# A ring of four instead of five for the scan's products, and two buffers for the tiles of gates

## The chip, the cores and the metric
One Trainium2 chip, one of its cores. The metric is the device time of one execution in microseconds (us). The kernel runs everything in fp32.

## The reference, cut to what matters
The input x is 32 samples of 128 channels x 64 x 22 positions (1408 tokens a sample). For each sample:

```
# layer 0: x = x + LN(fuse([mamba_f(gn(x)), mamba_b(gn(x)[reversed])]))
xz = x @ in_w.T; xi, z = split(xz); xc = silu(conv4(xi) + conv_b)     # 256 channels
dt, Bm, Cm = split(xc @ xproj_w.T); dt = softplus(dt @ dt_w.T + dt_b)
h = exp(dt * A) * h + (dt * u) * Bm        # 16 states a channel, along 22 positions
y = sum_s(h * Cm) + xc * D;  y * silu(z) @ out_w.T
# layer 1, tokens t of the sample:
e = exp(w2 . tanh(f_i + g_j + b1) + b2) * (j < i);  t = t + (e / sum e) @ ln(t)
probs = softmax(ln(t) @ router_w + router_b); top 2 of 8, normed
t = t + sum_e gate_e * (ln(t) @ expert_w[e] + expert_b[e])
```

The 22 positions are scanned in both directions (f and b), for 64 sequences a sample.

## The kernel before, in words
The 64 sequences of a sample are three chunks (22, 21, 21), so with two directions there are 6 units of up to 484 columns. A unit is 16 steps (NG); a step is 16 channels times 8 states on the 128 partitions, for both halves of the states (NSH = 2). Over 32 samples that is 3072 steps. The work of a step K:

- SP loads the step's rows of dt and dt*u from DRAM into RR, a ring of four (L738).
- ACT makes the decay, exp(dt * A), two activations into two PSUM banks (L889, tile ps); it waits until the product of step K-2 has read these banks.
- POOL makes the driving term dt*u*B into DBU, two buffers (L832).
- DVE scans, two instructions, in place in PSUM (L1209), and then multiplies by C into a slot of HC (L1219), which is called "con" in the table. HC has NHC = 5 slots; step K writes slot K modulo NHC and waits for the sum numbered (K - NHC) // QUAD.
- PE adds up four steps (QUAD = 4) at a time into one PSUM bank (L1033, called "add", sixteen matmul records each); the sum b needs product 4b+3. Every second sum is preceded by a product with D (L1027), and DVE multiplies the finished half of a unit with the gate z (L1231, "gate").

Beside the scan run the next unit's convolution and projections (PE L1045 and others, ACT TH, DT, SP; DVE XC, G), and of the sample itself or the one before: the layer norms (DVE st, mv, va, T), the attention, whose tanh on ACT (L947, THS) and sums on PE (L1081, L1095) are the largest share, and the experts.

The experts' part works in blocks of three or four tiles of 128 tokens, 352 tiles in all. The gates of a block are written to DRAM (hand_g, job "gs"), and for each tile SP loads them spread over all partitions into PR, 128 x 1024 numbers, 512 KB (L753, "gl"). POOL multiplies PR by the tokens X3T in place (L840, "gx"), PE sums over the eight experts (L1162 to L1165, "out"), and ACT copies the result (L998, "outc"). There is one PR, so the load of a tile waits until the "out" of the tile before is done. Before it the ranking of the experts uses PR as scratch (L1327, L817 to L820).

Each engine runs its instructions in an order written out beforehand. The function plan() makes a table of jobs: for each its engine, how long it is taken to be, when it is due (in steps) and what it follows. The function arrange() plays this table through: an engine that is free takes of its ready jobs the one due first; what follows on another engine is ready only after a hand-over time (lag), 0.15 or 0.2 us, and 2.0 us after a job of SP. The result is only the order on each engine; the waits are on semaphores, by counts. Two samples make one pass of the loop, and their orders repeat in all of its passes. The planned lengths that matter below: "exp" 0.58 each, "scan" 1.07 each, "con" 1.07, "add" 1.8 (2.75 every second one), "gl" 2.5, "gx" 2.4.

Of the kernel before, what the change touches and what calls it, by code (L numbers as in the profile page):

```python
# [13 lines left out]
P = 128  # L14
# [4 lines left out]
EXPERTS = 8  # L19
# [5 lines left out]
def hybrid_kernel(nc, x, in_wT, conv_wT, conv_b, xproj_w, xprojT, dt_wT, dt_b, Alog, Dp, out_w, fuseT,  # L25
# [13 lines left out]
    HALF = NG // H2  # L39
    UNITS = CH * DIRS  # L40
    RINGK = 4
    NHC = 5
    QUAD = 4
    PW = BANK
    SAMPLES = 2
# [2 lines left out]
    MAXT = max(len(b) for b in BLOCKS)  # L48
# [9 lines left out]
    with ctx:  # L58
        def sb(name, shape, dt=F32):
            return ctx.enter_context(nc.sbuf_tensor(name, shape, dt))  # L60

        def sem(name):
# [55 lines left out]
        YN = sb("YN", [P, PW])  # L118
        X3 = sb("X3", [P, PW])
        X3T = sb("X3T", [P, PW])  # L120
        PR = sb("PR", [P, EXPERTS, P])
        PT = sb("PT", [EXPERTS, PW])
        LG = sb("LG", [P, MAXT, EXPERTS])
        LP = sb("LP", [P, MAXT, EXPERTS])
# [9 lines left out]

        FT, XHT, OUT = OB, YN, X3
        cb, ones, lnb = w_dt[ROW1:ROW1 + 1, :, :], CP[ROW1:ROW1 + 1, :], lnb_[ROW1:ROW1 + 1, :]
        CMP, CMQ = (PR[:, :, :].rearrange("p a n -> p (a n)")[:, i * PW:i * PW + MAXT * EXPERTS * EXPERTS]
                    .rearrange("p (t e) -> p t e", e=EXPERTS) for i in range(2))
        hand = nc.dram_tensor("hand", [2, 2, H2 * P, CW], F32, kind="Internal").ap()
        hand_g = nc.dram_tensor("hand_g", [2, EXPERTS, PW], F32, kind="Internal").ap()  # L140
# [25 lines left out]
                      "ld_du1 ld_du2 ld_du3 st_bc ld_b0 ld_b1 ld_c0 ld_c1 dt_marked da_ready dbu_done scan_done hc_done y_sum g_done o_ps o_ev ow_ready p_link ge_done rank_done var_y rstd_y xt_ps t12_ev "  # L166
                      "var_t rstd_t xh_ready xht_ps xht_ev fr_ps fc_ev fc_ready gr_ps gr_ev th_att sc_mm exp_done mask_done "
                      "oo_done t2_done var_x rstd_x x3_ready x3t_ps x3t_ev lg_ps lg_ev lg_ready pexp pg_ready "
                      "pt_ps pt_ev st_g ld_g gx_done out_ps out_ev s_out").split()
        sm = {name: sem(name) for name in per_sample}  # L170
        (v_link, s_x, s_xb, gn_stats, gn_avg, gn_ev, gn_var, gn_rstd, xn_ready, x_ps, x_th, xc_ready, z_ps, z_th, z_ready,
         cp_ps, cp_ready, dt_ps, dt_in, e_done, sp_ready, dt_done, du_ready, st_dt, st_du, ld_dt0, ld_dt1, ld_dt2, ld_dt3, ld_du0,
         ld_du1, ld_du2, ld_du3, st_bc, ld_b0, ld_b1, ld_c0, ld_c1, dt_marked, da_ready, dbu_done, scan_done, hc_done, y_sum, g_done, o_ps, o_ev, ow_ready, p_link, ge_done, rank_done, var_y, rstd_y, xt_ps, t12_ev,
         var_t, rstd_t, xh_ready, xht_ps, xht_ev, fr_ps, fc_ev, fc_ready, gr_ps, gr_ev, th_att, sc_mm, exp_done, mask_done,
         oo_done, t2_done, var_x, rstd_x, x3_ready, x3t_ps, x3t_ev, lg_ps, lg_ev, lg_ready, pexp, pg_ready,
         pt_ps, pt_ev, st_g, ld_g, gx_done, out_ps, out_ev, s_out) = (sm[name] for name in per_sample)
        ld_dt, ld_du, ld_b, ld_c = (ld_dt0, ld_dt1, ld_dt2, ld_dt3), (ld_du0, ld_du1, ld_du2, ld_du3), (ld_b0, ld_b1), (ld_c0, ld_c1)
        nums = sorted(s.num for s in sm.values())
        assert nums == list(range(nums[0], nums[-1] + 1))
# [144 lines left out]
        def arrange(jobs):  # L324


            lag = {"pe": 0.2, "dve": 0.15, "act": 0.2, "pool": 0.15, "sp": 2.0}
            need = {k: len(set(j[3])) for k, j in jobs.items()}
            after = defaultdict(list)
            for k, j in jobs.items():  # L330
                for f in set(j[3]):
                    after[f].append(k)
            ready = {e: [] for e in lag}
            busy = {e: False for e in lag}
            order = {e: [] for e in lag}
# [12 lines left out]

            for k, j in jobs.items():
                if need[k] == 0:  # L350
                    put(ready[j[0]], (j[2], next(tick), k))
            now = 0.0
            while True:
                for e in lag:
                    if busy[e] or not ready[e]:
                        continue
                    skipped, chosen = [], None
                    while ready[e]:
                        entry = take_least(ready[e])
                        if jobs[entry[2]][4] is None or free_banks:  # L360
                            chosen = entry[2]
                            break
                        skipped.append(entry)
                    for entry in skipped:
                        put(ready[e], entry)
                    if chosen is None:
                        continue
                    _, us, _, _, frees = jobs[chosen]
                    order[e].append(chosen)
                    busy[e] = True  # L370
                    if frees is not None:
                        b = free_banks.pop(0)
                        bank_of[chosen] = b
                        before[chosen] = last_use.get(b)
                        last_use[b] = frees
                        holder[frees] = b
                    put(events, (now + us, next(tick), 0, e, chosen))
                if not events:
                    break
                now, _, what, e, k = take_least(events)  # L380
                if what == 0:
                    busy[e] = False
                    put(events, (now + lag[e], next(tick), 1, e, k))
                    for f in after[k]:
                        if jobs[f][0] == e and e != "sp":
                            need[f] -= 1
                            if need[f] == 0:
                                put(ready[e], (jobs[f][2], next(tick), f))
                else:
                    if k in holder:  # L390
                        free_banks.append(holder[k])
                    for f in after[k]:
                        if jobs[f][0] != e or e == "sp":
                            need[f] -= 1
                            if need[f] == 0:
                                put(ready[jobs[f][0]], (jobs[f][2], next(tick), f))
            assert sum(map(len, order.values())) == len(jobs), [k for k in jobs if need[k]][:9]
            return order, bank_of, before

        def body(n, S, prev, first=False):  # L400
# [88 lines left out]
            def plan():  # L489
# [146 lines left out]
                for m, b in enumerate(moes):  # L636
# [14 lines left out]
                    add(("ptc", m), "act", 0.6, at + 5, ("pt", m))  # L651
                    add(("gs", m), "sp", 1.0, at + 5.5, ("ptc", m))
                    for k in range(nt):
                        add(("gl", m, k), "sp", 2.5, at + 6 + 3.5 * k, ("gs", m), k and ("out", m, k - 1) or None, k and ("gl", m, k - 1) or None)
                        add(("gx", m, k), "pool", 2.4, at + 7 + 3.5 * k, ("gl", m, k), ("x3c", m))
                        add(("out", m, k), "pe", 2.8, at + 8 + 3.5 * k, ("gx", m, k), frees=("outc", m, k))
                        add(("outc", m, k), "act", 0.25, at + 8.5 + 3.5 * k, ("out", m, k))
                    add(("so", m), "sp", 0.8, at + 8.5 + 3.5 * nt, ("outc", m, nt - 1))
# [26 lines left out]
            with nc.Block() as block:  # L685
                @block.sync
                def _(sp):
                    for key in order["sp"]:
# [52 lines left out]
                        if what == "gs":  # L741
                            m = key[1]
                            a, L = cols(moes[m])
                            sp.wait_ge(pt_ev, m + 1)
                            if m >= 2:
                                sp.wait_ge(ld_g, 16 * moe_n[m - 1])
                            sp.dma_start(hand_g[m % 2, :, 0:L], PT[:, 0:L]).then_inc(st_g, 16)
                        if what == "gl":
                            _, m, k = key
                            sp.wait_ge(st_g, 16 * (m + 1))  # L750
                            if moe_n[m] + k:
                                sp.wait_ge(out_ps, moe_n[m] + k)
                            sp.dma_start(PR[:, :, :], hand_g[m % 2, :, k * P:(k + 1) * P].unsqueeze(0).broadcast_to([P, EXPERTS, P])  # L753
                                         ).then_inc(ld_g, 16)
                        if what == "so":
                            m = key[1]
                            b = moes[m]
# [16 lines left out]
                def _(pool):  # L774
# [8 lines left out]
                    for key in order["pool"]:  # L783
# [51 lines left out]
                        if what == "gx":  # L835
                            _, m, k = key
                            i = moe_n[m] + k
                            pool.wait_ge(ld_g, 16 * (i + 1))
                            pool.wait_ge(x3t_ev, m + 1)
                            pool.tensor_tensor(PR[:, :, :], PR[:, :, :], X3T[:, k * P:(k + 1) * P].unsqueeze(1).broadcast_to([P, EXPERTS, P]),  # L840
                                               ALU.mult).then_inc(gx_done, 1)
                        if what == "sp":
                            _, u, h = key
# [158 lines left out]
                def _(pe):  # L1002
# [12 lines left out]
                    for key in order["pe"]:  # L1015
# [137 lines left out]
                        if what == "out":  # L1153
                            _, m, k = key
                            t = BLOCKS[moes[m]][k]
                            A = claim(key)
                            pe.wait_ge(gx_done, moe_n[m] + k + 1)
                            pe.wait_ge(pt_ev, m + 1)
                            if (moe_s[m], t) in done_tile:
                                pe.wait_ge(t2_done, done_tile[moe_s[m], t] + 1)  # L1160
                            o = ps[:, A, 0:P]
                            pe.matmul(o, T12[:, t * P:(t + 1) * P], ident[:, :], start=True, stop=False)  # L1162
                            for e in range(EXPERTS):
                                pe.matmul(o, ew[:, e, :], PR[:, e, :], start=False, stop=False)  # L1164
                            pe.matmul(o, eb[:, :], PT[:, k * P:(k + 1) * P], start=False, stop=True).then_inc(out_ps, 1)  # L1165
                        if what in ("gm1", "gm2"):
                            A = claim(key)
# [259 lines left out]
```

## Time and profile before

| | |
|---|---|
| median of 3 runs | 14014.29 us (14000.14 to 14026.57) |
| the profiled execution | 13976.45 us, span 13974.7 us |
| busy: DVE / ACT / PE / POOL | 86% / 82% / 77% / 70% of the span |
| mean granted TensorE clock | 0.842 of full speed |
| DMA | 153 GB/s, queue q1 50.4% of 16 engines' span |
| steps of the scan | 3072 |

The span goes from the first to the last instruction of the core, and the run's own time is 1.8 us longer. Busy shares are over the whole span. The page's slices are even from the second to the last but one: there are no stages after one another, so all stretches in the middle look alike. PE is TensorE's matmuls, DVE VectorE, ACT ScalarE, POOL GpSimd, SP SyncE, which only issues DMAs here. Idle time is put down to what ended it.

### The profile page before, as it was taken

What the parts mean: (1) busy time and instruction counts of PE and PEld (TensorE: products, weight loads), DVE (VectorE), ACT (ScalarE), POOL (GpSimd) and SP (SyncE); (2) the same over time, 40 slices, a digit from 0 to 9 for tenths busy, and PEclk for the clock granted to TensorE, in tenths of its full rate; (3) what the DMA queues carried; (4) which work ended last, traced back from release to release, by engine and by line L of the source; (5) the groups of instructions that cost most, each with busy time, mean ns of one, the idle gap of its engine ahead of it and who ended that gap; (6) DMA issues with size and microseconds to landing.
All of it is one profiled execution on the core that took longest, in us unless ns stands there. A gap on an engine that the chain in (4) does not pass through costs nothing. (4 is left out here: it accounts for less than half of the span.)

```text
span 13974.7 us, 193328 instructions
## 1 busy us (share of the span) xinstructions
PE 10733.9 (77%) x58860; PEld 4796.3 (34%) x58860; DVE 11965.9 (86%) x15733; ACT 11447.8 (82%) x21393; POOL 9741.4 (70%) x6198
## 2 busy tenths in 40 slices
PE   4777787777777777877777777877777777777776
PEld 1233333333333333333333333333333333333333
DVE  7889888898988989888898888888889888898983
ACT  4888888888888888888888887888878888888886
POOL 5677767676766777767777677776677677777773
PEclk7888888888888888888888888888888888888887
DMA  4455555555555555555555555554555455555552
GB/s 139 152 154 159 157 153 157 155 156 156 156 154 157 154 153 163 154 154 159 152 160 154 156 158 150 158 152 153 156 153 157 151 153 153 158 154 154 159 156 69
DMA packets 1470461, 2133.60 MB, mean 153 GB/s; under 512 B 85555, under 2 KB 1447916, under 8 KB 1469294
## 3 DMA queue, kind: packets, MB, share of 16 engines
q1 hardware_dynamic: 1469294, 2120.00, 50.4%
q8 instruction: 493, 8.08, 0.3%
q14 instruction: 674, 5.52, 0.1%
HBM read 1898.05 MB, written 221.65 MB: 152 GB/s over the span
## 5 line engine op out<-in xcount | busy, mean ns | idle before, releaser
L832 POOL TENSOR_TENSOR DBU<-RR,BR 128x924 f32<-128x924 f32 (+1 forms) x3072 | 6708.8, 2190 | 2557.8 <-DVE ps L1209 2084.3
L1209 DVE TENSOR_TENSOR_SCAN ps<-ps,DBU 128x484 f32<-128x484 f32 (+1 forms) x6144 | 6714.1, 1127 | 889.0 <-ACT ps L889 446.9
L947 ACT ACTIVATE THS<-GR,FC 128x512 f32<-128x512 f32 (+6 forms) x10752 | 5754.6, 598 | 306.5 <-PE ps L1081 243.6
L889 ACT ACTIVATE ps<-RR,aneg 128x484 f32<-128x484 f32 (+1 forms) x6144 | 3803.2, 642 | 861.2 <-DVE HC L1219 678.1
L1219 DVE TENSOR_TENSOR HC<-ps,CR 128x924 f32<-128x924 f32 (+1 forms) x3072 | 3481.4, 1134 | 180.7 <-PE ps L1033 95.7
L1081 PE MATMUL ps<-THS,w2b 128*32 128x512 f32 (+8 forms) x21504 | 2563.8, 549 | 1369.1 <-ACT THS L947 1199.7
L1033 PE MATMUL ps<-HC,sel 128*32 128x484 f32 (+1 forms) x12288 | 1687.5, 670 | 199.0 <-DVE HC L1219 198.2
L1045 PE MATMUL ps<-XP,w_conv 128*128 128x462 f32 (+1 forms) x3088 | 1451.3, 615 | 82.0 <-PEq L1369 29.5
L1081 PEld LDWEIGHTS ps<-THS,w2b 128*32 128x32 f32 x21504 | 556.5, 115 | 2720.5 <-ACT THS L947 1732.3
L840 POOL TENSOR_TENSOR PR<-PR,X3T 128x1024 f32<-128x1024 f32 x352 | 830.6, 2360 | 790.9 <-DMA PR<-hand_g 753.5
L1045 PEld LDWEIGHTS ps<-XP,w_conv 128*128 128x128 f32 x3088 | 604.4, 205 | 909.2 <-issue 712.6
L1033 PEld LDWEIGHTS ps<-HC,sel 128*32 128x32 f32 x12288 | 431.2, 125 | 1335.2 <-issue 925.1
L1164 PE MATMUL ps<-PR,ew 128*128 128x128 f32 x5632 | 884.3, 324 | 0.0
L1164 PEld LDWEIGHTS ps<-PR,ew 128*128 128x128 f32 x5632 | 855.2, 240 | 0.0
L1095 PE MATMUL ps<-XH,EX 128*128 128x129 f32 x4224 | 626.8, 305 | 56.9 <-POOL EX L864 30.0
L1095 PEld LDWEIGHTS ps<-XH,EX 128*128 128x128 f32 x4224 | 565.4, 213 | 215.4 <-issue 89.8
L906 ACT ACTIVATE TH<-ps 128x462 f32<-128x462 f32 (+1 forms) x772 | 422.5, 547 | 217.1 <-PE ps L1046 135.4
L1027 PE MATMUL ps<-XC,diag 128*128 128x462 f32 (+1 forms) x768 | 572.9, 839 | 3.6 <-DVE G L1231 3.6
L1162 PE MATMUL ps<-ident,T 128*128 128x128 f32 x704 | 196.5, 367 | 463.8 <-issue 226.2
L1052 PE MATMUL ps<-XP,w_z 128*128 128x462 f32 (+1 forms) x772 | 465.6, 703 | 68.4 <-DVE T L1281 34.1
L955 ACT ACTIVATE EX<-ps,b2c 128x512 f32<-128x512 f32 (+3 forms) x672 | 392.8, 584 | 144.1 <-PE ps L1081 143.2
L1106 PE MATMUL ps<-w_fo,G 128*128 128x128 f32 x2816 | 398.6, 308 | 122.6 <-issue 83.3
(128 smaller groups left out, 10663.5 us busy)
## 6 DMA issues: line engine op xcount, KB each, us to landing
RR<-hand SPq DMA_DIRECT2D x4096, 231.0 KB
RR<-hand SPq DMA_DIRECT2D x2056, 242.0 KB
PR<-hand_g SPq DMA_DIRECT2D x352, 512.0 KB, 6.1
BR<-hand_bc SPq DMA_DIRECT2D x256, 231.0 KB
CR<-hand_bc SPq DMA_DIRECT2D x256, 231.0 KB
hand<-DT SPq DMA_DIRECT2D x128, 462.0 KB, 4.9
hand<-SP SPq DMA_DIRECT2D x128, 462.0 KB, 5.9
BR<-hand_bc SPq DMA_DIRECT2D x130, 242.0 KB
```

The costliest lines, as they stand in the source:

```text
L832: pool.tensor_tensor(DBU[:, K % 2, :, 0:w], RR[:, K // 2 % 2, 1, g % 2, 0:w].unsqueeze(1).broadcast_to([P, NSH, w]), BR[:, u % 2, :, 0:w], ...
L840: pool.tensor_tensor(PR[:, :, :], PR[:, :, :], X3T[:, k * P:(k + 1) * P].unsqueeze(1).broadcast_to([P, EXPERTS, P]), ALU.mult).then_inc(gx ...
L889: act.activation(ps[:, DA_BANK + K % 2 * NSH + j, 0:w], RR[:, K // 2 % 2, 0, g % 2, 0:w], ACT.Exp, scale=aneg[:, d, HALF * hb + 2 * t + pa ...
L947: act.activation(THS[:, t % RING, 0:width(p, q)], GR[:, start_of(p, q):edges(p)[1]], ACT.Tanh, bias=FC[:, 16 * kt + 4 * q + r:16 * kt + 4 ...
L1027: pe.matmul(ps[:, Y_BANK, 0:w], diag[:, d, h, :], XC[:, u % 2, h, 0:w], start=True, stop=False, skip_group_check=True)
L1033: last = pe.matmul(ps[32 * t:32 * t + 32, Y_BANK, 0:w], sel[:, par, :], HC[:, (QUAD * b + i) % NHC, j, 0:w], start=False, stop=(QUAD * r + ...
L1045: pe.matmul(o, w_conv[:, d, t, h * P:(h + 1) * P], taken(d, c, t), start=(t == 0), stop=False)
L1081: pe.matmul(ps[32 * q:32 * q + 32, S, at:at + L], w2b[:, r, :], THS[:, (t + q) % RING, 0:L], start=(r == 0), stop=(r == 3), skip_group_che ...
L1095: last = pe.matmul(ps[:, A, 0:P + 1], EX[:, at:at + P], XH[:, kt, :], start=(kt == 0), stop=(kt == it))
L1164: pe.matmul(o, ew[:, e, :], PR[:, e, :], start=False, stop=False)
L1209: dve.tensor_tensor_scan(a, a, DBU[:, K % 2, j, 0:w], 0.0, ALU.mult, ALU.add).then_inc(scan_done, 1)
L1219: dve.tensor_tensor(HC[:, K % NHC, :, 0:w], ps[:, DA_BANK + K % 2 * NSH:DA_BANK + K % 2 * NSH + NSH, 0:w], CR[:, u % 2, :, 0:w], ALU.mult) ...
```

## The change
HC gets four slots instead of five, and PR two buffers instead of one: tile i uses buffer i modulo 2. The number of steps in a sum (QUAD) is not touched. The load of tile i waits for the "out" of tile i-2 instead of i-1, and its landing is counted on one of two semaphores. The ranking's scratch lies in buffer 0. In the table the load follows the "out" before last, and a job of a new kind, "way", of 3.0 us, with a lane of its own and no hand-over time, stands between the load and POOL's product; no instruction is issued for it.

```diff
-    NHC = 5
+    NHC = 4
     QUAD = 4
...
-        PR = sb("PR", [P, EXPERTS, P])
+        PR = sb("PR", [P, 2, EXPERTS, P])
...
-        CMP, CMQ = (PR[:, :, :].rearrange("p a n -> p (a n)")[...]
+        CMP, CMQ = (PR[:, 0, :, :].rearrange("p a n -> p (a n)")[...]
...
-            lag = {"pe": 0.2, "dve": 0.15, "act": 0.2, "pool": 0.15, "sp": 2.0}
+            lag = {"pe": 0.2, "dve": 0.15, "act": 0.2, "pool": 0.15, "sp": 2.0, "way": 0.0}
...
-                        if jobs[f][0] == e and e != "sp":
+                        if jobs[f][0] == e and e not in ("sp", "way"):
...
-                        if jobs[f][0] != e or e == "sp":
+                        if jobs[f][0] != e or e in ("sp", "way"):
...
-                        add(("gl", m, k), "sp", 2.5, at + 6 + 3.5 * k, ("gs", m), k and ("out", m, k - 1) or None, k and ("gl", m, k - 1) or None)
-                        add(("gx", m, k), "pool", 2.4, at + 7 + 3.5 * k, ("gl", m, k), ("x3c", m))
+                        add(("gl", m, k), "sp", 2.5, at + 6 + 3.5 * k, ("gs", m), k > 1 and ("out", m, k - 2) or None, k and ("gl", m, k - 1) or None)
+                        add(("gw", m, k), "way", 3.0, at + 6.5 + 3.5 * k, ("gl", m, k))
+                        add(("gx", m, k), "pool", 2.4, at + 7 + 3.5 * k, ("gw", m, k), ("x3c", m))
...
                             if m >= 2:
-                                sp.wait_ge(ld_g, 16 * moe_n[m - 1])
+                                for j in range(2):
+                                    sp.wait_ge(ld_g[j], 16 * ((moe_n[m - 1] + 1 - j) // 2))
...
                             sp.wait_ge(st_g, 16 * (m + 1))
-                            if moe_n[m] + k:
-                                sp.wait_ge(out_ps, moe_n[m] + k)
-                            sp.dma_start(PR[:, :, :], hand_g[...]).then_inc(ld_g, 16)
+                            i = moe_n[m] + k
+                            if i >= 2:
+                                sp.wait_ge(out_ps, i - 1)
+                            sp.dma_start(PR[:, i % 2, :, :], hand_g[...]).then_inc(ld_g[i % 2], 16)
...
-                            pool.wait_ge(ld_g, 16 * (i + 1))
+                            pool.wait_ge(ld_g[i % 2], 16 * (i // 2 + 1))
...
-                                pe.matmul(o, ew[:, e, :], PR[:, e, :], start=False, stop=False)
+                                pe.matmul(o, ew[:, e, :], PR[:, (moe_n[m] + k) % 2, e, :], start=False, stop=False)
```

## Rows read from the trace of the kernel before

**Rows 1.** Page, part 1; then one stretch: PE, PEld, DVE, ACT, POOL, clock, DMA.

```profile
PE 10733.9 (77%) x58860; PEld 4796.3 (34%) x58860; DVE 11965.9 (86%) x15733; ACT 11447.8 (82%) x21393; POOL 9741.4 (70%) x6198
...
6000.00:6873.00 873.00, 680.45 (x3767) 308.37 (x3771) 765.01 (x997) 732.95 (x1370) 623.14 (x395) 0.85 0.52 157
```

**Rows 2.** Groups of instructions: xcount | busy us, mean ns | idle before and its releasers.

```profile
L1209 DVE TENSOR_TENSOR_SCAN ps<-ps,DBU 128x484 f32<-128x484 f32 (+1 forms) x6144 | 6714.1, 1127 | 889.0 <-ACT ps L889 446.9 <-POOL DBU L832 435.9
...
L1219 DVE TENSOR_TENSOR HC<-ps,CR 128x924 f32<-128x924 f32 (+1 forms) x3072 | 3481.4, 1134 | 180.7 <-PE ps L1033 95.7
```

**Rows 3.** Waits of DVE: total us, times, longest.

```profile
DVE ps L1209 <- ACT ps L889: 446.9, 329, 7.7
DVE ps L1209 <- POOL DBU L832: 435.9, 226, 31.8
...
DVE HC L1219 <- PE ps L1033: 95.7, 73, 3.6
```

**Rows 4.** Waits of POOL and ACT.

```profile
POOL DBU L832 <- DVE ps L1209: 2084.3, 1595, 5.1
POOL DBU L832 <- DMA RR<-hand: 331.7, 237, 5.2
...
ACT ps L889 <- DVE HC L1219: 678.1, 478, 10.7
ACT X L998 <- PE ps L1165: 347.6, 168, 13.6
```

**Rows 5.** Timeline at the first sum and at the 765th: start, length, instructions, idle before.

```profile
113.49 3.15 PE L1033 MATMUL ps<-HC,sel 128*32 128x484 f32 x16 [3.47 <-DVE HC L1219]
113.53 1.25 ACT L889 ACTIVATE ps<-RR,aneg 128x484 f32<-128x484 f32 x2 [0.49 <-DVE HC L1219]
...
115.61 1.17 DVE L1219 TENSOR_TENSOR HC<-ps,CR 128x968 f32<-128x968 f32 x1
...
13687.68 1.11 DVE L1219 TENSOR_TENSOR HC<-ps,CR 128x924 f32<-128x924 f32 x1
...
13690.87 1.12 DVE L1219 TENSOR_TENSOR HC<-ps,CR 128x924 f32<-128x924 f32 x1
...
13691.21 1.76 PE L1033 MATMUL ps<-HC,sel 128*32 128x462 f32 x16
```

**Rows 6.** Timeline of DVE at the first two of the 31 places with four scans together.

```profile
701.32 4.15 DVE L1209 TENSOR_TENSOR_SCAN ps<-ps,DBU 128x462 f32<-128x462 f32 x4
...
705.92 2.13 DVE L1219 TENSOR_TENSOR HC<-ps,CR 128x924 f32<-128x924 f32 x2
...
709.13 1.13 DVE L1209 TENSOR_TENSOR_SCAN ps<-ps,DBU 128x462 f32<-128x462 f32 x1 [0.54 <-ACT ps L889]
...
1289.51 2.15 DVE L1219 TENSOR_TENSOR HC<-ps,CR 128x924 f32<-128x924 f32 x2 [0.49 <-PE ps L1033]
```

**Rows 7.** Timeline of DVE and ACT around a late sum.

```profile
6007.97 1.12 DVE L1219 TENSOR_TENSOR HC<-ps,CR 128x924 f32<-128x924 f32 x1
...
6010.46 0.64 ACT L889 ACTIVATE ps<-RR,aneg 128x462 f32<-128x462 f32 x1
...
6015.10 1.12 DVE L1219 TENSOR_TENSOR HC<-ps,CR 128x924 f32<-128x924 f32 x1 [3.40 <-PE ps L1033]
```

**Rows 8.** The gate tiles: the load's landing; POOL's product and waits; waits of SP.

```profile
DMA to landing us min/median/max: 4.9/6.1/8.9
...
L840 POOL TENSOR_TENSOR PR<-PR,X3T x352: 2340/2358/2407, 444.1 to 13963.7; 128x1024 f32<-128x1024 f32 x176
...
POOL PR L840 <- DMA PR<-hand_g: 753.5, 289, 10.6
...
SPq L752 <- PE ps L1165: 867.8, 226, 12.1
```

**Rows 9.** Timeline of DVE, the first and the last of 122 waits behind L840.

```profile
635.22 2.14 DVE L1209 TENSOR_TENSOR_SCAN ps<-ps,DBU 128x462 f32<-128x462 f32 x2 [3.86 <-POOL DBU L832]
...
13625.09 2.14 DVE L1209 TENSOR_TENSOR_SCAN ps<-ps,DBU 128x462 f32<-128x462 f32 x2 [0.98 <-POOL DBU L832]
```

More of the change, by code:

```diff
@@ L136, in hybrid_kernel @@
         cb, ones, lnb = w_dt[ROW1:ROW1 + 1, :, :], CP[ROW1:ROW1 + 1, :], lnb_[ROW1:ROW1 + 1, :]
-        CMP, CMQ = (PR[:, :, :].rearrange("p a n -> p (a n)")[:, i * PW:i * PW + MAXT * EXPERTS * EXPERTS]
+        CMP, CMQ = (PR[:, 0, :, :].rearrange("p a n -> p (a n)")[:, i * PW:i * PW + MAXT * EXPERTS * EXPERTS]
                     .rearrange("p (t e) -> p t e", e=EXPERTS) for i in range(2))
@@ L168, in hybrid_kernel @@
                       "oo_done t2_done var_x rstd_x x3_ready x3t_ps x3t_ev lg_ps lg_ev lg_ready pexp pg_ready "
-                      "pt_ps pt_ev st_g ld_g gx_done out_ps out_ev s_out").split()
+                      "pt_ps pt_ev st_g ld_g0 ld_g1 gx_done out_ps out_ev s_out").split()
         sm = {name: sem(name) for name in per_sample}
@@ L175, in hybrid_kernel @@
          oo_done, t2_done, var_x, rstd_x, x3_ready, x3t_ps, x3t_ev, lg_ps, lg_ev, lg_ready, pexp, pg_ready,
-         pt_ps, pt_ev, st_g, ld_g, gx_done, out_ps, out_ev, s_out) = (sm[name] for name in per_sample)
+         pt_ps, pt_ev, st_g, ld_g0, ld_g1, gx_done, out_ps, out_ev, s_out) = (sm[name] for name in per_sample)
+        ld_g = (ld_g0, ld_g1)
         ld_dt, ld_du, ld_b, ld_c = (ld_dt0, ld_dt1, ld_dt2, ld_dt3), (ld_du0, ld_du1, ld_du2, ld_du3), (ld_b0, ld_b1), (ld_c0, ld_c1)
@@ L750, in _ @@
                             sp.wait_ge(st_g, 16 * (m + 1))
-                            if moe_n[m] + k:
-                                sp.wait_ge(out_ps, moe_n[m] + k)
-                            sp.dma_start(PR[:, :, :], hand_g[m % 2, :, k * P:(k + 1) * P].unsqueeze(0).broadcast_to([P, EXPERTS, P])
-                                         ).then_inc(ld_g, 16)
+                            i = moe_n[m] + k
+                            if i >= 2:
+                                sp.wait_ge(out_ps, i - 1)
+                            sp.dma_start(PR[:, i % 2, :, :], hand_g[m % 2, :, k * P:(k + 1) * P].unsqueeze(0).broadcast_to([P, EXPERTS, P])
+                                         ).then_inc(ld_g[i % 2], 16)
                         if what == "so":
@@ L837, in _ @@
                             i = moe_n[m] + k
[L838 removed]
+                            pool.wait_ge(ld_g[i % 2], 16 * (i // 2 + 1))
                             pool.wait_ge(x3t_ev, m + 1)
[L840 removed]
+                            pool.tensor_tensor(PR[:, i % 2, :, :], PR[:, i % 2, :, :], X3T[:, k * P:(k + 1) * P].unsqueeze(1).broadcast_to([P, EXPERTS, P]),
                                                ALU.mult).then_inc(gx_done, 1)
```

## The prediction, made before the changed kernel ran
> **What bounds the kernel now.** I read the page's busy shares first, then one period of the loop over samples, then the waits of each engine, and last the timeline around the sums of the scan's output. DVE is busy longest, 11965.9 of 13974.7 us (86%), ACT 82%, PE 77%, POOL 70% [rows 1]. A stretch of 873 us in mid-run has the same picture: DVE 765, ACT 733, PE 680, POOL 623 [rows 1]. No engine is full. The kernel is a recurrence of 3072 steps that all engines serve, each with an order fixed beforehand, so 13975/3072 = 4.55 us a step stand against 3.39 us of DVE work for it (two scans of 1.127 and a product of 1.134, [rows 2]) and some 0.5 us of other DVE work. What is left, about 2000 us, is idle time of DVE, and the reader is to see who ends it [rows 3]: the decay from ACT 446.9, the driving term from POOL 435.9, and PE with the ring HC, the subject of the change, 95.7 us in 73 waits; the rest lies with the sums of the attention and other side work. In return ACT waits 678.1 us for DVE's product, POOL 2084.3 us for DVE's scans [rows 4]: the engines take turns at being late, and a microsecond that DVE loses is not always a microsecond of the end.
>
> **The ring of four.** The product of step K (L1219) writes slot K modulo the ring, and PE adds up four steps at once (L1033): the edit says nothing of that number, QUAD stays four. With five slots, product 4b+4 has a free slot, and product 4b+5 is the first that needs sum b. With four, product 4b+4 needs it itself. So the path from product 4b+3 through PE to the next writer gets one step shorter on DVE's side: two scans and a product, 3.39 us. There are 767 such places.
>
> How late is the sum? In the first of them the product 4b+3 ends at 113.4, the sixteen matmuls end at 116.64, and product 4b+4 started at 115.61: 1.0 us too early for four slots. In the 765th the product ended at 13688.8, the matmuls ended at 13692.97, and product 4b+4 started at 13690.87 [rows 5]. Taken over all 767 places in this way, from the first to the last, the sum ends 4.74 us (median) after product 4b+3, mostly because PE has a matmul group of something else in hand; quarters of the places lie under 3.1 and over 6.1. In the order of before, product 4b+4 would come too early at 623 places, by 1574 us in all.
>
> DVE's order isn't that of before, though. The table that lays out the orders gives the sum 1.8 us plus 0.15 and 0.2 us for the hand-overs, and two scans 2.14 us, so it sees the product not ready when the scans of its step are over, and puts the next ready thing ahead: the scans of step 4b+5, one or both, which need neither the slot nor PE. The trace has that order already, at 31 places, where a sum was planned late: four scans in a row (4.15 us), then the gate and two products (2.13), or after 0.49 us of waiting for PE the two products at once [rows 6]. With one scan ahead at every place, the same count gives 462 places and 969 us; with both ahead, 344 places and 542 us. I take 542: most sums are planned past the first scan. What a single late sum looks like stands at 6015: DVE sits 3.40 us with the product, and everything behind it sits too [rows 7].
>
> The second price is behind that product. Exp 4b+6 on ACT waits for product 4b+4 (it frees the PSUM bank). Today two scans and a product, at least 3.1 us, lie between product K and scan K+2. With both scans moved ahead only product 4b+5 is left, 1.13 us. An exp is 0.64 us long and starts 0.1 us after the product when ACT waits for it [rows 5], but behind something else it ends later: the product of 6007.97 ends at 6009.09, ACT is held by a copy that waits for PE, and the exp starts at 6010.46 and ends at 6011.1, 2.0 us after the product [rows 7]. Over all products, from the fourth (ends 113.4, its exp 0.1 us behind, [rows 5]) to the last but three (ends 13723.54, exp ends 13725.56), the median is 1.83 us, and over the 768 of this position the excess above 1.13 us is 871 us. At the first place of [rows 6] this wait is seen (0.54 us). ACT's order will put this exp first where it can, since it is due earliest, and part of the excess overlaps the first wait; I take a third, 290 us. Both bounds: nothing (at those 31 places the waits at the product and at the scan behind it are 0.49 us in the mean, against 0.43 at the same positions elsewhere, 0.06 x 768 = 46 us), and 969 + 871 = 1840.
>
> So 542 + 290 = 832 us of new waiting on DVE. Of it I let half reach the end: where DVE comes late, the 446.9 + 435.9 us that it waits today for ACT and POOL [rows 3] shrink, and PE and ACT catch up with the attention. That is 832/2 = 416 us.
>
> The Trainium skill (Trace Analysis, Optimization Strategy) says that a gap which repeats for a stretch on the engine that should be full can mean that too few buffers were allocated for the next tile. Today's row agrees in small, 73 gaps and 95.7 us with five slots [rows 3]; by that rule four slots without a smaller sum are a step in the wrong direction, and every fourth product should show the gap.
>
> **Two buffers for the gate tiles.** The load of a tile of gates (L753) must now wait only for the use before last. It takes 6.1 us from issue to landing, 4.9 at least, while the table counts 2.5 + 2.0 = 4.5 us. So POOL reaches its product with the tokens (L840, 2.36 us) too early at 289 of 352 tiles and waits 753.5 us, and SP stands 867.8 us in 226 waits before it may issue the load, with the loads of the scan queued behind [rows 8]. With the two buffers a load can be issued while the tile before is multiplied and summed, and the entry "way" makes the table's figure 2.5 + 2.0 + 3.0 = 7.5 us, above the 6.1 seen; POOL's other work moves into the gap. Nearly all of the 753.5 us may go. What DVE gets of it is smaller: POOL is ahead of DVE most of the time. Of DVE's 226 waits for the driving term, those with an L840 just before it on POOL are 122, from 635.22 (3.86 us) to 13625.09 (0.98 us), 209 us in all [rows 9]. ACT's 347.6 us before the copy of the tile's result (L998, [rows 4]) depend on the same chain; they end a DVE wait in 38 us by the same count. 209 + 38 = 247 us; a tile in five will still be late (SP's own order slips), so I take 200. Bounds: 0 (the place where POOL sits moves, and another wait ends the step) and 247 plus the rest of ACT's 347.6 us at the half that I used above, about 400. The added instructions are none: the same 352 loads and products, one more semaphore, and a second wait ahead of most stores to hand_g, on loads long landed by then. Cover for the second load in flight: the DMA engines are busy 0.52 [rows 1]; if it stretched a scan load, that would show in POOL's 331.7 us [rows 4].
>
> The Trainium skill (Trainium Kernel Development and Optimization, Best Practices) says to double-buffer so that DMA overlaps compute. By it alone the full 753.5 us would be the prize; the rows make it DVE's 209 us, since the wait is on an engine that is 70% busy.
>
> **Sum.** Of the profiled execution, 13976.45 us (span 13974.7): + 416 - 200 = + 216, or 14192. The median of the runs is 14014.29, 38 us above the profiled one, so 14230 us, + 1.5%.
>
> **Rivals.** *The ring costs nothing (faster).* The four scans in a row at the 31 places hide the sum, and those stretches go at 15.0 us for four steps against 17.8 in the mean. Then only 46/2 us are lost and 200 won: about 13840. For it: an order that foresees the sum, and about 2.3 us of other DVE work for each four steps that can fill. Against it: the 31 places are only two positions of the loop, repeated, and both were planned with a sum known to be late. It holds if the new waits at L1219 stay under some 300 us. *The ring costs in full.* One scan ahead at most places, the exp pinch added, little absorbed: (969 + 871) x 0.5 = 920, and only 100 won: about 14830; it decides if ACT's exp after product 4b+4 regularly ends past the 1.13 us. *No change.* Loss and gain cancel (both near 200): 14014. *The change doesn't do what it says.* Sums over two steps with a ring of four would leave two free slots, and no product would wait longer than today. The code keeps four, so this is the reason for the sign, not a case beside it.
>
> **How the numbers follow.** Forecast (14080 to 14480): 0.48. In full (above): 0.20. Ring free, or the gain larger: 0.22. Cancelled: 0.10. A measurement of this kernel tells about 0.2%, 28 us, from no change. Slower: 0.48 + 0.20 = 0.68; same 0.10; faster 0.22. The range reaches down to the free ring, 13840, and up to 14750, short of the full price by a little.
>
> **What would show it.** DVE L1219 waiting for PE L1033: from 95.7 to some 500 to 700 us; under 300 the first rival is right. DVE scans waiting for ACT L889 must not fall much below 446.9, as the exp pinch refills them. POOL L840 waiting for the DMA: under 200 from 753.5. SP L753 waiting for PE: near nothing. DVE waiting for L832: down by 200. Busy times of all engines unchanged within 0.5%. If the span is shorter although L1219 waits over 500 us, the step that failed is the half that I let through.

## The result and the profile after

The changed kernel takes 13939.55 us (median of 6 runs, 13923.82 to 13963.69) against 14007.9 us beside it on the same chip: 0.9951, interval 0.9937 to 0.9966. It is 0.5% faster where 1.5% slower was forecast: under the main forecast (14080 to 14480 us), inside the outer range (13840 to 14750). The profiled execution has a span of 13922.1 us, 52.6 us less than before.

The page of the changed kernel, busy times and the groups that the change touches (count, busy us, mean ns, idle before it and what ended most of it):

```profile
PE 10762.5 (77%) x58860; PEld 4691.4 (34%) x58860; DVE 11900.4 (85%) x15733; ACT 11452.4 (82%) x21393; POOL 9719.6 (70%) x6198
...
L1213 DVE TENSOR_TENSOR_SCAN ps<-ps,DBU 128x484 f32<-128x484 f32 (+1 forms) x6144 | 6691.9, 1127 | 619.2 <-ACT ps L893 356.1
...
L1223 DVE TENSOR_TENSOR HC<-ps,CR 128x924 f32<-128x924 f32 (+1 forms) x3072 | 3472.0, 1131 | 500.3 <-PE ps L1037 434.7
...
L844 POOL TENSOR_TENSOR PR<-PR,X3T 128x1024 f32<-128x1024 f32 x352 | 831.0, 2361 | 85.6 <-DMA PR<-hand_g 85.4
```

The waits of DVE, POOL, ACT and SP in the changed kernel (total us, times, longest):

```profile
DVE HC L1223 <- PE ps L1037: 434.7, 313, 8.0
DVE ps L1213 <- ACT ps L893: 356.1, 325, 7.7
DVE ps L1213 <- POOL DBU L836: 256.1, 81, 33.0
...
POOL DBU L836 <- DVE ps L1213: 2807.2, 1796, 8.5
POOL PR L844 <- DMA PR<-hand_g: 85.4, 42, 11.0
...
ACT X L1002 <- PE ps L1169: 276.3, 137, 14.2
...
SPq L756 <- PE ps L1169: 145.7, 92, 15.0
```

Both parts do what was said of them. The ring: DVE waits 434.7 us for the sum in 313 waits, where it was 95.7 us in 73 [rows 3]. The buffers: POOL waits 85.4 us for the tiles of gates, where it was 753.5 [rows 8], SP 145.7 instead of 867.8, and DVE waits 256.1 us for the driving term instead of 435.9 [rows 3]. The landing of a load took 7.2 us in the median instead of 6.1. The busy times of the four engines are the same within 0.6%. What was expected to grow and did not is DVE's wait for the exp: 356.1 us, from 446.9.

A late sum in the changed kernel, DVE and PE (start, length, instructions, idle before):

```profile
6011.84 0.64 DVE L1256 SCALAR_TENSOR_TENSOR G<-TH,ps 128x484 f32<-128x484 f32 x1
...
6011.79 0.79 PE L1169 MATMUL ps<-PT,eb 8*128 8x128 f32 x2
6012.51 1.91 PE L1031 MATMUL ps<-XC,diag 128*128 128x462 f32 x2
6014.35 2.75 PE L1037 MATMUL ps<-HC,sel 128*32 128x462 f32 x16
...
6017.25 1.12 DVE L1223 TENSOR_TENSOR HC<-ps,CR 128x924 f32<-128x924 f32 x1 [4.77 <-PE ps L1037]
```

PE is still in the sum over the experts when the fourth product is there, then comes the product with D, then the sum, and DVE's next product waits 4.77 us for it. Where the order has the scans of the next step ahead, it looks so (DVE, the changed kernel):

```profile
6062.84 1.16 DVE L1223 TENSOR_TENSOR HC<-ps,CR 128x968 f32<-128x968 f32 x1
6063.91 2.22 DVE L1213 TENSOR_TENSOR_SCAN ps<-ps,DBU 128x484 f32<-128x484 f32 x2
6066.30 1.17 DVE L1213 TENSOR_TENSOR_SCAN ps<-ps,DBU 128x484 f32<-128x484 f32 x1 [0.17 <-ACT ps L893]
6069.28 1.17 DVE L1223 TENSOR_TENSOR HC<-ps,CR 128x968 f32<-128x968 f32 x1 [1.80 <-PE ps L1037]
```

Counted over all 767 places, the table put one scan of the next step ahead of product 4b+4 at 260, both at 190 and none at 317. DVE came to that product 4.07 us after product 4b+3 (median), where it came after 2.14 before, and the sum ended after 4.02 us instead of 4.74. DVE's idle time before the product, counted in the same way, is 216 us at the 317 places, 159 us at the 260 and 66 us at the 190.

The same count answers the second price of the prediction, the scans of step 4b+6 that wait for their exp. They waited 95 us in the changed kernel and 90 us before. Of the 95, 86 us lie at the 190 places with both scans ahead, 2 us at the 260 and 6 us at the 317.

### The profile page after: what moved, and what is told of

Its sections match the earlier page's. It is cut to its first block and busy times, and to the rows that moved or that the text cites. A ratio compares the mean times of both kernels' runs of the same rounds, so it can differ in the third digit from the quotient of the medians.

```text
span 13922.1 us, 193327 instructions
## 1 busy us (share of the span) xinstructions
PE 10762.5 (77%) x58860; PEld 4691.4 (34%) x58860; DVE 11900.4 (85%) x15733; ACT 11452.4 (82%) x21393; POOL 9719.6 (70%) x6198
## 5 line engine op out<-in xcount | busy, mean ns | idle before, releaser
L1213 DVE TENSOR_TENSOR_SCAN ps<-ps,DBU 128x484 f32<-128x484 f32 (+1 forms) x6144 | 6691.9, 1127 | 619.2 <-ACT ps L893 356.1
L1223 DVE TENSOR_TENSOR HC<-ps,CR 128x924 f32<-128x924 f32 (+1 forms) x3072 | 3472.0, 1131 | 500.3 <-PE ps L1037 434.7
L1085 PE MATMUL ps<-THS,w2b 128*32 128x512 f32 (+8 forms) x21504 | 2722.5, 575 | 1451.2 <-ACT THS L951 1321.3
L1037 PE MATMUL ps<-HC,sel 128*32 128x484 f32 (+1 forms) x12288 | 1625.6, 649 | 213.2 <-DVE HC L1223 213.1
L844 POOL TENSOR_TENSOR PR<-PR,X3T 128x1024 f32<-128x1024 f32 x352 | 831.0, 2361 | 85.6 <-DMA PR<-hand_g 85.4
L1168 PE MATMUL ps<-PR,ew 128*128 128x128 f32 x5632 | 746.4, 290 | 0.0
L1168 PEld LDWEIGHTS ps<-PR,ew 128*128 128x128 f32 x5632 | 719.6, 207 | 0.0
L1110 PE MATMUL ps<-w_fo,G 128*128 128x128 f32 x2816 | 452.9, 335 | 160.7 <-issue 84.3
L1064 PE MATMUL ps<-XC,w_cp 128*40 128x462 f32 (+1 forms) x772 | 413.3, 666 | 138.7 <-DVE XC L1244 123.8
```

What stands on the lines that cost most here:

```text
L844: pool.tensor_tensor(PR[:, i % 2, :, :], PR[:, i % 2, :, :], X3T[:, k * P:(k + 1) * P].unsqueeze(1).broadcast_to([P, EXPERTS, P]), ALU.mul ...
L1037: last = pe.matmul(ps[32 * t:32 * t + 32, Y_BANK, 0:w], sel[:, par, :], HC[:, (QUAD * b + i) % NHC, j, 0:w], start=False, stop=(QUAD * r + ...
L1085: pe.matmul(ps[32 * q:32 * q + 32, S, at:at + L], w2b[:, r, :], THS[:, (t + q) % RING, 0:L], start=(r == 0), stop=(r == 3), skip_group_che ...
L1168: pe.matmul(o, ew[:, e, :], PR[:, (moe_n[m] + k) % 2, e, :], start=False, stop=False)
L1213: dve.tensor_tensor_scan(a, a, DBU[:, K % 2, j, 0:w], 0.0, ALU.mult, ALU.add).then_inc(scan_done, 1)
L1223: dve.tensor_tensor(HC[:, K % NHC, :, 0:w], ps[:, DA_BANK + K % 2 * NSH:DA_BANK + K % 2 * NSH + NSH, 0:w], CR[:, u % 2, :, 0:w], ALU.mult) ...
```

## The experiments

All ratios are to the kernel before, run beside it on the same chip.

**One part alone.** Three kernels take the change apart, the fourth takes away the new order.

```diff
# e1_ring4, on the kernel before
-    NHC = 5
+    NHC = 4
# e3_way_only, on the kernel before (the lag entry and its two tests as in the change)
+ add(("gw", m, k), "way", 3.0, at + 6.5 + 3.5 * k, ("gl", m, k))
- add(("gx", m, k), "pool", 2.4, at + 7 + 3.5 * k, ("gl", m, k), ("x3c", m))
+ add(("gx", m, k), "pool", 2.4, at + 7 + 3.5 * k, ("gw", m, k), ("x3c", m))
# e4_ring4_oldorder, on e1_ring4: the table's row of con
- K >= NHC and ("add", (K - NHC) // QUAD) or None
+ K >= 5 and ("add", (K - 5) // QUAD) or None
# e5_no_way, on the changed kernel: the job "gw" out, "gx" follows "gl"
```

> The kernel before with HC of four slots and nothing else changed (one PR, no way job). Theory A: the ring of four has a price of its own, and the two buffers pay it back: DVE waits 400 to 450 us at L1219 for PE as in the changed kernel, POOL still waits some 750 us for PR, and the ratio to before is 1.005 to 1.012. Theory B: the new wait only takes the place of other waits of DVE, the ring costs nothing: ratio 0.998 to 1.002, with DVE's waits for ACT and POOL shorter by what L1219 waits more.

> The kernel before (five slots, one PR) with the way job of 3.0 us in the table, so only orders differ. Theory A: POOL's wait comes from an order that counts the load at 4.5 us where it takes 6.1, so the order alone takes it from 753.5 to under 200 us and gives most of the gain: ratio 0.990 to 0.995. Theory B: with one buffer a chain of load, product and sum stays, moved later, so POOL's wait falls but SP still stands some 800 us for the sum before and ratio is 0.997 to 1.002: the second buffer is needed.

> Four slots in the code, but the table keeps the dependence of a ring of five, so every engine runs in the order of before and only the waits are those of four slots. Theory A: what made the ring cheap is the order, scans of the next step ahead of the product; without it the counted 1574 us of waits at L1219 come up (1000 to 1600), and the ratio is 1.03 to 1.06. Theory B: the slack of the other engines absorbs a wait wherever it is: waits at L1219 of 1000 us and over, but a ratio under 1.015.

> The changed kernel without the way job (four slots, two PR). Theory A: POOL's order comes too early again: the load is issued earlier by the second buffer, but the table puts the product 4.5 us behind it where it lands after some 7; POOL waits 400 to 800 us for PR, ratio to before 1.000 to 1.008. Theory B: two buffers let the load run ahead by themselves: POOL waits under 250 us, and the ratio is that of the changed kernel, 0.995.

Measured: e1_ring4 1.0227 (1.0214 to 1.024), e3_way_only 0.9933 (0.9919 to 0.9947), e4_ring4_oldorder 1.0661 (1.0647 to 1.0675), e5_no_way 1.0035 (1.0021 to 1.0049). The ring alone costs more than either theory said, 300 us. The way alone came out 0.7% faster, in theory A's range; POOL's wait for PR fell from 753.5 to 295.8 us, not to under 200, and SP's for the sum is 632.1. (How much of the 0.7% is the way's own is not shown; see the nudges below.) Without the way, two buffers leave POOL 397 us of waiting, the lower edge of theory A of e5_no_way, and its ratio is in theory A's range. The old order costs a little more than theory A's 1.06. Waits of DVE for PE at the ring, and for POOL, in e1_ring4, then in e4_ring4_oldorder:

```profile
DVE ps L1209 <- POOL DBU L832: 425.8, 204, 32.7
DVE HC L1219 <- PE ps L1033: 393.1, 309, 3.3
```

```profile
DVE HC L1219 <- PE ps L1033: 1713.9, 650, 7.2
DVE ps L1209 <- POOL DBU L832: 328.7, 109, 30.3
```

The second fence is the clean one. Played through, the table of e4_ring4_oldorder gives every engine exactly the order of the kernel before, and there the waits for four slots come to 1713.9 us in 650 places; the count on the trace of before had given 1574 us in 623. They are 1618 us more than before, and the median is 914 us longer (14908.73 against 13995.01): 56% of the new waiting reached the end. The granted clock was lower too, 0.813 against 0.842, and what that adds is not separated. So the order is what makes the ring bearable, and the half that the prediction let through fits this case. In e1_ring4 the new waiting is only 297 us, but 300 us came out at the end.

**The missing cells, and the sums over two steps.** e7 and e9 have the two buffers with five slots. The room was made by using the unit matrix in the product with D, so these kernels leave out the scaling by D: their result is another one, with the same matmuls and four small setup products less.

```diff
# e7_ring5_pr2_way, on the changed kernel (e9_ring5_pr2: the same on e5_no_way)
-    NHC = 4
+    NHC = 5
- pe.matmul(ps[:, Y_BANK, 0:w], diag[:, d, h, :], XC[...]
+ pe.matmul(ps[:, Y_BANK, 0:w], ident[:, :], XC[...]
- eb = sb("eb", [EXPERTS, P])
+ eb = lnb_[0:EXPERTS, :]
# e8_ring4_way, on e3_way_only
-    NHC = 5
+    NHC = 4
# e6_sum2, on the changed kernel
-    QUAD = 4
+    QUAD = 2
- add(("add", b), "pe", 1.8 + 0.95 * half, QUAD * b + 3.8, ...
+ add(("add", b), "pe", 0.45 * QUAD + 0.95 * half, QUAD * b + QUAD - 0.2, ...
```

> The changed kernel with HC of five slots again. To find the room, the product with D uses the unit matrix in place of the scaled one (same size and count of matmuls, another value, four small setup products less), and the expert bias shares a tensor with the layer norm's bias. Theory A, the parts add: the ring costs 2.3% wherever it is, so two buffers, the way and five slots together give 0.972 to 0.980 of before. Theory B, they share a slack: the two buffers' gain with five slots is only what the way gave alone plus little, ratio 0.985 to 0.992, and the ring's price in the changed kernel is under 1%.

> As e7 (five slots, two PR, unit matrix in place of the scaled one) without the way job. With four slots the second buffer alone gave 14295 to 14034 us, 1.8%. Theory A, it gives the same with five: ratio 0.980 to 0.986. Theory B, the second buffer mended what the ring of four had spoiled (ACT's copies waiting for the sums over the experts, 544 us with the ring alone against 348 before), and gives under 0.7% with five: 0.993 to 1.000.

> Four slots, one PR, with the way job. The way alone gave 0.7% with five slots. Theory A: the same here, 1.0227 less 0.007, so 1.013 to 1.018, and the second buffer is then worth over 1.5% by itself in the changed kernel. Theory B: the way brings most of what the second buffer brings, POOL's wait for PR falls from 810 to under 300 us, ratio 1.000 to 1.008.

> The changed kernel with sums over two steps instead of four (QUAD 2, the table's length of a sum halved), what the title says. Twice as many sums of half the size, the same matmuls. Product 2b+4 needs sum b, so two products lie between a sum's last product and the writer that needs it. Theory A: the wait at L1223 for PE falls from 434.7 to under 100 us and the span by at least half of that: ratio to before 0.975 to 0.987. Theory B: the sums interrupt PE's groups twice as often, other waits take their place, ratio 0.991 to 0.999.

Measured, with the cells from above:

| | one buffer | one, way | two buffers | two, way |
|---|---|---|---|---|
| five slots | 1 | 0.9933 | 0.9872 (0.9853 to 0.9891) | 0.9909 (0.9889 to 0.9928) |
| four slots | 1.0227 | 1.0194 (1.0178 to 1.021) | 1.0035 | 0.9951 |

e7 is its theory B: the parts do not add to 0.972 to 0.980. e9 gained 1.3%, between its two ranges and nearer to A; e8 came out just above its theory A, though POOL's wait for PR fell to 220.0 us, which its theory B had asked for. The ring costs 2.3% and 2.6% with one buffer, 1.7% and 0.4% with two. A table like this invites a story for every cell. The way even changes sign: it gives 0.8% with four slots and two buffers, and costs 0.4% with five. That asked for the next experiment.

The sums over two steps, e6_sum2, took the ring's wait away altogether (no wait of DVE for PE at L1223 is left) and still gave only 0.9965 (0.9953 to 0.9977), its theory B. The matmuls of the sums, in e6_sum2 and then in the changed kernel:

```profile
L1037 PE MATMUL ps<-HC,sel 128*32 128x484 f32 (+1 forms) x12288 | 3139.6, 636 | 338.5 <-DVE HC L1223 336.6
```

```profile
L1037 PE MATMUL ps<-HC,sel 128*32 128x484 f32 (+1 forms) x12288 | 1625.6, 649 | 213.2 <-DVE HC L1223 213.1
```

The same 12288 matmuls of about the same length each keep PE busy for 3139.6 us (first fence) instead of 1625.6 (second, the changed kernel). A matmul of the sum writes 32 of the 128 output rows; the four steps of a sum go to four different strips and ran beside each other, the two steps of a shorter sum go to two. So the sums keep PE busy 1514 us longer, and PE as a whole 678 us longer (11440.4 instead of 10762.5). Of the 435 us that DVE no longer waits at the ring, 164 came back as waits for POOL's driving term (420.1 instead of 256.1) and 203 in front of L1235, L1256 and L1285. That the longer sums are the cause of these is likely, but no run shows it.

**How much is the draw of the order?** The table is played through once, and a change anywhere in it reorders jobs of every engine. Three nudges change one planned length by 0.01 us, with no instruction changed, added or taken away. In the kernel before, the first puts another job at 60 of the 396 positions of PE's order of one pass, the second at 22, the third at 9. In the changed kernel it is 60, 18 and none: the third nudge leaves the orders of PE, DVE, ACT and POOL as they are and swaps two neighbouring jobs of SP, so n3_after is nearly the changed kernel a second time and no draw of its own.

```diff
# n1_...: exp 0.58 -> 0.59;  n2_...: con 1.07 -> 1.08;  n3_...: dbu 2.15 -> 2.16
- add(("exp", K, j), "act", 0.58, ...
+ add(("exp", K, j), "act", 0.59, ...
```

> The kernel before, with the planned length of an exp in the table 0.59 us instead of 0.58 and nothing else: no instruction changes, only the order that comes out of the table, in some hundred places. It measures what chance in the order does. Theory A (the cells of ring, buffers and way differ by their own mechanisms): ratio to before within 0.3% of 1. Theory B (the table's order is a lottery of one per cent, and differences between the cells under one per cent mean nothing): off by 0.5% or more either way.

> The ring of four alone, table nudged in the same way (exp 0.59). Theory A: 1.020 to 1.026 as before the nudge. Theory B: anywhere from 1.010 to 1.035.

> Five slots, two PR, way (unit matrix in place of the scaled one), table nudged (exp 0.59). Theory A: 0.988 to 0.994. Theory B: it moves by over 0.5%; if down, the parts add after all, and the small price of the ring in the changed kernel was chance.

> The changed kernel, table nudged (exp 0.59). Theory A: 0.992 to 0.998, the ring costs under 0.8% against five slots with two buffers. Theory B: the changed kernel had a lucky order; nudged it comes out at 1.000 or above, and the ring's price is 1 to 2% here too.

> The kernel before, the planned length of a con 1.08 us instead of 1.07, nothing else: a third draw of the order. Theory B (lottery): 0.985 to 1.01, not necessarily 1; if below 0.995 again, the order of before was an unlucky one. Theory A (order chance is small, the first nudge gained by its own mechanism): 0.997 to 1.003.

> The ring of four alone, con 1.08. The ring's price against n2_before: by the first two draws 2.3% and 1.0%. Theory A (a price of its own, some 1%, plus chance): 1.005 to 1.02 of n2_before. Theory C (no price, all chance): within 0.5% of n2_before or under it.

> Five slots, two PR, way (unit matrix in place of the scaled one), con 1.08. Against n2_before the buffers and the way gave 0.9% and 0.6% in two draws. Theory A: 0.3 to 1.2% under n2_before again. Theory C: the sign changes.

> The changed kernel, con 1.08. Theory A: between n2_ring4 and n2_ring5_pr2_way, the ring's price 0.4 to 1.5%; against n2_before within 0.5%, which makes the measured 0.5% gain of the change a matter of the draw. Theory C: clearly under n2_before, by 0.5% and over, which makes the gain the change's own.

> The kernel before, the planned length of a dbu 2.16 us instead of 2.15: a fourth draw. By the first three (1, 0.9906, 1.0054) it lies between 0.985 and 1.01.

> The changed kernel, dbu 2.16. Theory A (mean gain near 0.3%, the rest is chance): 0.990 to 1.002 to the kernel before, on either side of n3_before. Theory C (a steady gain, since the changed kernel has come out at 0.9951, 0.9952 and 0.9962): 0.9945 to 0.9965 again, and under n3_before.

| ratio to before | as written | exp 0.59 | con 1.08 | dbu 2.16 | mean |
|---|---|---|---|---|---|
| five slots, one buffer | 1 | 0.9906 | 1.0054 | 0.9952 | 0.9978 |
| four slots, one buffer | 1.0227 | 1.0001 | 1.0223 | | 1.0150 |
| five slots, two, way | 0.9909 | 0.9844 | 0.9898 | | 0.9884 |
| the changed kernel | 0.9951 | 0.9952 | 0.9962 | 0.9954 | 0.9955 |

Each entry has an interval of up to 0.2% either way. The kernel before moves over 1.5% by nudges of a hundredth of a microsecond, the ring of four alone over 2.3%; theory A of n1_before and n1_ring4 is refuted, and n1_ring4 fell out even of the range that theory B gave it.

n1_ring5_pr2_way moved by 0.65%, theory B as well, but it moved together with n1_before. n2_ring4 is 1.7% over n2_before, its theory A; n2_ring5_pr2_way is 1.6% under it, more than its theory A's 1.2%; n1_after kept its ratio, theory A, but the ring's price there is 1.1%, over theory A's 0.8%. The changed kernel stayed within 0.1%, in three orders that differ. That is theory C of n3_after as to its value, which says little, as n3_after is no new order; and n3_before came out beside it (0.9952 and 0.9954), so its "under n3_before" failed.

Against the kernel before of the same nudge the change is 0.5% faster, 0.5% slower, 0.9% faster and equal. (The third, 0.9% under n2_before, is what theory C of n2_after asked for; the second and the fourth speak against it.) Nothing ties the draw of one kernel to that of another under the same nudge, so the pairs mean little by themselves; the means, 0.9978 and 0.9955 (the second also without n3_after), differ by less than the kernel before differs between its own draws. That the change gains anything of its own is not shown. n1_before, the kernel before with exp 0.59, was the fastest of the kernels that leave nothing out: 0.9906 (0.9889 to 0.9922).

What does hold in all three draws is that four slots cost more than five. With one buffer the ring costs 300, 141 and 237 us (medians of one job: 13970.88 less 13829.92 for the second, 14334.15 less 14096.91 for the third), with two buffers 156 and 97 us in the jobs where both ran together (second and third draw), and 0.4% or some 60 us across two jobs (the first). In the second draw the ring costs no less with two buffers (156 us) than with one (141), so that the buffers make the ring cheaper is not shown. The new waits at the ring are about as long in both cases, 297 to 346 us with one buffer and 322 to 464 with two. DVE's two waits in the nudged pairs, exp 0.59: n1_before, n1_ring4, then n1_ring5_pr2_way and n1_after.

```profile
DVE ps L1209 <- POOL DBU L832: 380.9, 212, 32.2
DVE HC L1219 <- PE ps L1033: 63.4, 60, 2.5
```

```profile
DVE HC L1219 <- PE ps L1033: 409.0, 341, 3.4
DVE ps L1209 <- POOL DBU L832: 319.7, 169, 33.0
```

```profile
DVE ps L1211 <- POOL DBU L834: 372.9, 154, 32.1
DVE HC L1221 <- PE ps L1035: 42.1, 35, 2.1
```

```profile
DVE HC L1223 <- PE ps L1037: 364.0, 300, 4.7
DVE ps L1213 <- POOL DBU L836: 254.9, 69, 32.5
```

With two buffers and the way, the ring's new wait (322 us here) goes with 118 us less of DVE's wait for POOL; with one buffer it goes with 61 us less. In the unnudged pair it is 429.2 to 256.1 with two, 435.9 to 425.8 with one, and in the third draw 429.8 to 291.9 against 450.8 to 473.2. That is the one interaction of the waits that three of three draws show. It needs both parts, by one draw each: with two buffers and no way (e9, e5) it is 478.0 to 442.6, with the way and one buffer (e3, e8) 390.2 to 383.6. A reason that fits is that a POOL which does not sit with a tile of gates (85 to 159 us of waiting in the changed kernel's three draws, instead of 687 to 810) has caught up by the time DVE comes out of its wait for PE. It is read from the waits, and no run took it away by itself.

The buffers did not pay by the way that the waits suggest. With five slots DVE's wait for POOL hardly moved (435.9 to 429.2, 380.9 to 372.9, 450.8 to 429.8), although those of them that follow a product with a tile of gates fell from 209 to 83 us in the first pair: the others grew. POOL itself waits longer for the scan's loads there, 768.1 us instead of 331.7 (739.3 and 787.0 in the other draws; 339.2 in the changed kernel), and the landing of a tile of gates takes 8.1 us in the median. The end still came 139, 77 and 225 us sooner. The lines are of e7_ring5_pr2_way, and then of e9_ring5_pr2, which is 1.3% faster than the kernel before with more of DVE's wait for POOL:

```profile
DVE ps L1211 <- POOL DBU L834: 429.2, 182, 31.1
DVE HC L1221 <- PE ps L1035: 43.4, 45, 2.1
POOL DBU L834 <- DMA RR<-hand: 768.1, 466, 6.6
```

```profile
DVE ps L1210 <- POOL DBU L833: 478.0, 238, 29.8
```

## Why the prediction was wrong, point by point

- *The orders change, scans of the next step go ahead.* Held: 450 of 767 places, and e4_ring4_oldorder shows what the order is worth, 1.0661 against 1.0227, though each number has a draw in it. At the other 317 places the table filled with side work or found the sum in time, which the prediction mentioned only in its first rival.
- *Waits at the ring, 542 us in 344 places.* 434.7 us in 313 places, and 364 and 486 in two nudged draws: a tenth to a third less. That it came so near is in part luck, as the count took both scans ahead at every place and the table put them there at 190; at the other places other work of DVE filled the time. The range of 500 to 700 that was named for this row was missed from below. The count of 1574 us for the old order came to 1713.9 us in e4_ring4_oldorder.
- *The exp pinch, 290 us.* The mechanism is there, the size is not. It needs both scans ahead, and the prediction took it at all 768 places where the table has 190. There the scans of step 4b+6 wait 86 us; over all places they wait 95 us, where it was 90. DVE's whole wait for the exp went from 446.9 to 356.1. Between four and five slots with the same nudge it changes by + 60, + 27 and + 7 us with one buffer, and by - 22, + 67 and - 71 us with two: no refill that all draws show.
- *Half of it reaches the end.* Held for 1618 us of waits in e4_ring4_oldorder (56%). In the changed kernel it was about a quarter over the three draws (some 60, 156 and 97 us for 391, 322 and 464 us of new waiting against five slots). Why a quarter stays open: DVE's waits for POOL fell at the same time, but with one buffer they hardly fell, and there the share was the whole, 41% and 69%.
- *The buffers and the way, 200 us.* At five slots 139, 77 and 225 us in three draws, 147 us in the mean. So the number held, but not the path: the 209 us of DVE's waits behind a product with a tile did shrink, to 83 us, and other waits for POOL took their place, as the lower bound of the prediction has it. The sign it named for a second load in flight, POOL's 331.7 us for the scan's loads, is there with five slots (739 to 787 us) and not in the changed kernel (339.2). What shrank in all three pairs is DVE's wait for PE at the gate (L1231, L1233 with five slots and two buffers), by 84, 47 and 93 us. No run shows how the buffers did that. At four slots the same part measured 2.7%, 0.5% and 2.6%.
- *The sum.* The failed step is the price of the ring, + 416 us, where the runs show + 104 us in the mean of three draws. Of the 312 us between them, with the half let through, 145 are the exp pinch, taken at every place instead of at a quarter of them; 75 are the waits at the ring, 392 us in the mean instead of 542; and 92 are that share itself, a quarter instead of half. The first rival, a free ring, does not hold either: it asked for new waits under some 300 us, and 339 came. With the buffers' - 147 us this makes - 43 us or - 0.3%, where the forecast had + 216 us of the profiled run. Against n1_before the changed kernel is 0.5% slower, so the sign of the difference is itself a matter of the draw.
- *What was left out.* The order of before was itself one draw of many. A span of 1.5% between draws is as large as the whole forecast, and the range and the 0.2% for "no change" treated it as nothing. The measured 0.9951 is real for these two programs; as a verdict on the idea it is one sample.
- *Sums over two steps.* The prediction took "The code keeps four" as the reason for a slower kernel. In e6_sum2 the sums over two steps took away the wait, and the time was that of the changed kernel (0.9965 and 0.9951).
- The rule of the Trainium skill on repeated gaps (Perfetto Trace Analysis, Optimization Strategy) agrees with the row: 73 gaps became 313. The gaps did not decide the time, as the sum above shows. The rule to double-buffer (Trainium Kernel Development and Optimization, Best Practices) agrees with the 753.5 us that became 85.4; at five slots the buffers and the way together gave 147 us of the end, in the mean of three draws.

## What to carry to other kernels

Where the order of several engines comes out of one table, nudge a planned length by a hundredth before you believe a gain of one per cent, and run the old kernel's nudges beside the new one's: here the old kernel alone moved by 1.5%. Look also at what the nudge changed, since one that leaves the orders as they are is no second sample. Such a table can be played through before the kernel runs, so count the places where it makes a move before you price what the move costs: here both scans went ahead at 190 places of 767. And when a group of matmuls is made smaller, ask first how many of them ran side by side.

## What the runs showed of the hardware that was not expected

Sums over two strips of 32 output rows kept PE busy 3139.6 us for the work that took 1625.6 us over four strips, at 636 and 649 ns a matmul: the strips run beside each other. In one sum of the changed kernel (at 5418.60 us) the first four matmul records start within 0.02 us; in e6_sum2 (at 5423.91 us) two start together, and the next two 0.4 us later. In e6_sum2 the mean granted TensorE clock was 0.907 of full speed against 0.842 in the changed kernel, with PE busy 82% of the span instead of 77%; in e4_ring4_oldorder it was 0.813 with PE busy 74%. The cores line of e6_sum2:

```profile
core 0: 13941.8 us, clock 0.907
```
